# Row maxima turned in one matmul onto 16 partitions, the fine piece one instruction earlier, the last row's end on VectorE

## What was changed

The maxima of a row lie side by side as 16 columns (8 heads times 2 tiles of 128 queries) and are turned by one matmul to 16 partitions of 128 elements, where before two matmuls turned 8 columns each to 8 partitions of 256. The coarse and the fine piece therefore have the shape 16x128, and each DMA reads 16 pieces of 256 bytes in place of 8 of 512. VectorE issues the fine piece ahead of the second logits of step 1, not behind them. For the last row of each layer (`last()`) GpSimd has no work: TensorE forms the denominators directly from both key tiles of `probs`, and VectorE multiplies, splits and adds the residual; ScalarE takes the last rows' `gated_hi` ahead of the output of the row before.

```diff
...
         return not isinstance(self.turns, int) or 0 <= self.off < ROWS
+
+    def last(self):
+        return isinstance(self.turns, int) and self.off == ROWS - 1
...
         gate_tanh = sb("gate_tanh", [P, 4, HG, TOK], f32)
-        row_max = sb("row_max", [P, 2, TT, HEADS], f32)
-        coarse = sb("coarse", [HEADS, 2, TOK], f16)
-        fine = sb("fine", [HEADS, 2, TOK], f16)
+        row_max = sb("row_max", [P, 2, HEADS * TT], f32)
+        coarse = sb("coarse", [HEADS * TT, 2, P], f16)
+        fine = sb("fine", [HEADS * TT, 2, P], f16)
         probs = sb("probs", [P, 2, HEADS, TT, TOK], f32)
...
         av_bank, den_bank = bank("av_bank"), bank("den_bank")
-        shift_ps = pb[0:HEADS, 0, :]
+        shift_ps = pb[0:HEADS * TT, 0, 0:P]
...
                 r = s.plus(-5)
-                if r.active():
+                if r.active() and not r.last():
                     b = r.ring(2)
...
                 r = s.plus(-3)
-                if r.active():
+                if r.active() and not r.last():
                     key_sum(r, 0)
...
                 r = s.plus(-5)
-                if r.active():
+                if r.active() and not r.last():
                     i = r.ring(2)
...
                 r = s.plus(-4)
-                if r.active():
+                if r.active() and not r.last():
                     b = r.ring(2)
...
                 r = s.plus(-3)
-                if r.active():
+                if r.last():
+                    pool.sem_inc(sum_ready, 2)
+                elif r.active():
                     key_sum(r, 1)
...
                 act.activation(qk_f32[m][:, b], ps[:, :, :], ACT.Copy, scale=scale).then_inc(qk_f32_ready[m], 1)
+
+            def high_gated(r):
+                if r.active():
+                    b = r.ring(2)
+                    act.wait_ge(gated_ready, r.count(1, 1))
+                    wait(act, out_psum, r.plus(-2).count(1, 1))
+                    act.activation(gated_hi[:, b], gated[:, b], ACT.Copy).then_inc(gated_hi_ready, 1)
...
                     act.activation(x_hi[:, i], x_norm[:, i], ACT.Copy).then_inc(x_hi_ready, 1)
+                if not s.active():
+                    high_gated(s.plus(-4))
                 r = s.plus(-5)
...
                         op.then_inc(stats_ready, 1)
-                r = s.plus(-4)
-                if r.active():
-                    b = r.ring(2)
-                    act.wait_ge(gated_ready, r.count(1, 1))
-                    wait(act, out_psum, r.plus(-2).count(1, 1))
-                    act.activation(gated_hi[:, b], gated[:, b], ACT.Copy).then_inc(gated_hi_ready, 1)
+                if s.active():
+                    high_gated(s.plus(-4))
                 if s.active():
...
                                                   in1=bias_q[:, h, t, :], scale=1.0 / FINE, scalar=-3.0e38,
-                                                  op0=ALU.add, op1=ALU.max, accum_out=row_max[:, i, t, place(h):place(h) + 1])
+                                                  op0=ALU.add, op1=ALU.max, accum_out=row_max[:, i, TT * place(h) + t:TT * place(h) + t + 1])
                 op.then_inc(max_done, 1)
...
+            def last_gated(r):
+                b = r.ring(2)
+                dve.wait_ge(avg_ready, r.count(1, 1))
+                dve.wait_ge(recip_ready, r.count(1, 1))
+                dve.tensor_tensor(gated[:, b].rearrange("p g t -> p (g t)"), avg[:, :, :].rearrange("p g t -> p (g t)"),
+                                  recip[:, :], ALU.mult).then_inc(gated_ready, 1)
+                dve.wait_ge(out_psum, r.plus(-2).count(1, 1))
+                dve.wait_ge(gated_lo_ready, r.plus(-1).count(1, 1))
+                dve.wait_ge(gated_hi_ready, r.count(1, 1))
+                dve.tensor_tensor(gated_lo[:, b], gated[:, b], gated_hi[:, b], ALU.subtract).then_inc(gated_lo_ready, 1)
+
+            def last_residual(r):
+                i = r.ring(2)
+                dve.wait_ge(res_in[i], r.lap(2, 16, 16))
+                dve.wait_ge(y_ready, r.plus(-1).count(1, 1))
+                dve.wait_ge(out_left, r.count(1, 1))
+                dve.tensor_tensor(y[:, i], y[:, i], attn[:, i], ALU.add).then_inc(y_ready, 1)
+
             def slot(s):
...
                         maxima(s.plus(-1), step)
+                    if step == 1 and s.plus(-2).active():
+                        fine_shift(s.plus(-2))
                     if step == 3 and s.plus(-4).active():
...
                         logits(r, h)
-                    if step == 1 and s.plus(-2).active():
-                        fine_shift(s.plus(-2))
                     r = s.plus(-4)
...
                             turn_reciprocal(r)
+                        if step == 4 and r.last():
+                            last_gated(r)
+                    r = s.plus(-5)
+                    if step == 4 and r.last():
+                        last_residual(r)
...
                 op.then_inc(av_psum, 1)
-                pe.wait_ge(sum_ready, r.count(2, g + 1))
+                if not r.last():
+                    pe.wait_ge(sum_ready, r.count(2, g + 1))
                 if g == 0:
                     wait(pe, den_left, r.plus(-1).count(1, 1))
-                for j in range(4):
-                    op = pe.matmul(den_bank[HC * j:HC * (j + 1), g, :], ones[:, :], probs_sum[:, g, j, :],
-                                   start=True, stop=True)
+                parts = [probs[:, r.ring(2), 4 * g:4 * (g + 1), t, :] for t in range(TT)] if r.last() else [probs_sum[:, g]]
+                for t, part in enumerate(parts):
+                    for j in range(4):
+                        op = pe.matmul(den_bank[HC * j:HC * (j + 1), g, :], ones[:, :], part[:, j, :],
+                                       start=(t == 0), stop=(t == len(parts) - 1))
                 op.then_inc(den_psum, 1)
...
                 i = r.ring(2)
-                for t in range(TT):
-                    op = pe.transpose(shift_ps[:, t * P:(t + 1) * P], row_max[:, i, t], ident[:, :])
-                op.then_inc(shift_psum, 1)
+                pe.transpose(shift_ps, row_max[:, i], ident[:, :]).then_inc(shift_psum, 1)
```

## The computation

```python
x = x + _L0_conv_ref(_gn(x), ...)
x = x + _L1_conv_ref(_gn(x), ...)

def _L0_conv_ref(in_data, nonbatched_bias, Wq, Wk, Wv, Wg, gating_bias, Wo, bo):
    ...
    logits = jnp.einsum('abhqc,abhkc->abhqk', q, k)      # one row of the grid: 8 heads, 256 x 256
    logits = logits + nonbatched_bias[:, None]           # layer 1 adds a mask over the keys
    weights = jax.nn.softmax(logits, axis=-1)
    wavg = jnp.einsum('abhqk,abhkc->abhqc', weights, v)
    ...
    gate = jax.nn.sigmoid(jnp.einsum('abld,ed->able', in_data, Wg) + gating_bias)
    out = jnp.einsum('able,oe->ablo', gate * wavg, Wo) + bo
```

## Baseline

| | before |
|---|---|
| time, median of 3 runs | 3687.65 us (3685.44 to 3690.11) |
| the profiled execution: time / span | 3685.48 us / 3683.7 us |
| TensorE matmul busy | 3485.9 us (95%) |
| VectorE busy | 3467.2 us (94%) |
| GpSimd busy | 3039.3 us (83%) |
| ScalarE busy | 2892.0 us (79%) |
| chain that ended last, by engine | TensorE 92%, VectorE 2%, DMA 2% |
| TensorE clock granted, mean of the run | 0.993 of full speed |

### Its profile

The page is one execution under the profiler, slowest core; times in us unless marked ns, Lnnn a source line. Parts: engine busy times, 40 slices in busy tenths (PEclk is TensorE's granted clock), DMA queues, the critical chain, the costliest instruction groups (busy, mean ns, idle before and its releaser), DMA issues.

```text
span 3683.7 us, 123322 instructions
## 1 busy us (share of the span) xinstructions
PE 3485.9 (95%) x36360; PEld 2625.5 (71%) x36360; DVE 3467.2 (94%) x11679; ACT 2892.0 (79%) x5393; POOL 3039.3 (83%) x2076
## 2 busy tenths in 40 slices
PE   0699999999999999999969999999999999999997
PEld 0577777777777777777737777777777777777775
DVE  7799999999999999999949999999999999999997
ACT  0588888888888888888847778777778777877875
POOL 3488888888888888888847888888888888888887
PEclk9999999999999999999989999999999999999998
DMA  9555555555555555555535556655666566655663
GB/s 381 148 121 115 115 116 119 116 115 116 117 117 115 117 115 119 115 115 116 114 113 115 117 117 118 120 118 117 118 118 119 117 118 116 122 116 117 118 121 74
DMA packets 454996, 454.09 MB, mean 123 GB/s; under 512 B 43136, under 2 KB 445696, under 8 KB 454416
## 3 DMA queue, kind: packets, MB, share of 16 engines
q1 hardware_dynamic: 247120, 252.90, 38.6%
q10 hardware_dynamic: 207808, 200.33, 19.7%
HBM read 182.39 MB, written 67.24 MB: 68 GB/s over the span
## 4 chain that ended last, share of the span: by engine, by line
PE 92%; DVE 2%; DMA 2%; issue 1%; SPq 1%; POOL 1%; ACT 1%; DVEq 0%; ACTq 0%; POOLq 0%
PE proj_b L769 19%; PE proj_a L769 18%; PE av_bank L796 14%; PE max_bank L780 13%; PE exp_bank L785 12%; PE proj_a L823 9%; PE den_bank L803 6%; PE proj_b L814 2%; DVE stats L613 1%; DMA k_stack<-k_lo 1%; DMA probs<-in_xT 1%; SPq L349 0%; DVE max_bank L683 0%; POOL probs_sum L449 0%; DVE probs L695 0%
## 5 line engine op out<-in xcount | busy, mean ns | idle before, releaser
L683 DVE CUSTOM_DVE_ANT_0 max_bank<-max_bank,bias_q 128x256 f32<-128x256 f32 x4096 | 1647.5, 444 | 147.0 <-PE max_bank L780 124.6
L449 POOL TENSOR_TENSOR probs_sum<-probs 128x1024 f32<-128x1024 f32 x512 | 1208.3, 2360 | 290.8 <-ACT probs L473 154.1
L695 DVE TENSOR_TENSOR probs<-exp_bank,bias_k 128x512 f32<-128x512 f32 x2048 | 1397.1, 682 | 7.5 <-PE exp_bank L785 7.5
L780 PE MATMUL max_bank<-k_stack,q_stack 96*128 96x256 f16 (+1 forms) x4096 | 787.0, 273 | 14.6 <-DMA k_stack<-k_lo 11.7
L785 PE MATMUL exp_bank<-q_stack,k_stack 100*128 100x256 f16 x4096 | 782.2, 272 | 10.2 <-DVE probs L695 7.6
L473 ACT ACTIVATE probs<-probs,mask_bias 128x1024 f32<-128x1024 f32 x512 | 572.8, 1148 | 60.3 <-DVE probs L695 60.2
L683 DVE DVE_READ_ACCUMULATOR2_ANT row_max<- 128x1 f32 x4096 | 580.2, 142 | 0.0
L476 ACT ACTIVATE probs<-probs 128x1024 f32<-128x1024 f32 x512 | 525.2, 1054 | 51.2 <-DVE probs L695 51.2
L796 PE MATMUL av_bank<-probs,v_sb 128*32 128x256 f32 x8192 | 549.1, 385 | 3.1 <-ACT probs L473 1.6
L780 PEld LDWEIGHTS max_bank<-k_stack,q_stack 96*128 96x128 f16 (+1 forms) x4096 | 380.7, 98 | 166.6 <-DVE row_max L683 105.8
L785 PEld LDWEIGHTS exp_bank<-q_stack,k_stack 100*128 100x128 f16 x4096 | 394.2, 97 | 72.9 <-DVE probs L695 12.7
(11 more groups left out here) (134 smaller groups left out, 7064.4 us busy)
## 6 DMA issues: line engine op xcount, KB each, us to landing
q_stack<-q_hi SPq DMA_DIRECT2D x512, 128.0 KB
k_stack<-k_hi SPq DMA_DIRECT2D x512, 128.0 KB
q_stack<-q_lo SPq DMA_DIRECT2D x256, 128.0 KB
k_stack<-k_lo SPq DMA_DIRECT2D x256, 128.0 KB
y<-in_xT ACTq DMA_DIRECT2D x128, 256.0 KB, 2.9
layer_out<-y ACTq DMA_DIRECT2D x128, 256.0 KB, 2.7
y<-layer_out ACTq DMA_DIRECT2D x128, 256.0 KB, 2.9
out<-y ACTq DMA_DIRECT2D x128, 256.0 KB, 3.2
```

Source lines behind the costliest of these rows:

```text
L449: pool.tensor_tensor(probs_sum[:, g], pr[:, :, 0, :], pr[:, :, 1, :], ALU.add).then_inc(sum_ready, 1)
L683: op = dve.tensor_tensor_reduce(out=max_bank[h % 2][:, t, :], in0=max_bank[h % 2][:, t, :], in1=bias_q[:, h, t, :], scale=1.0 / FINE, scal ...
L695: dve.tensor_tensor(probs[:, r.ring(2), h], exp_bank[h % 2][:, :, :], bias_k[:, h], ALU.add).then_inc(logits_ready, 1)
L780: op = pe.matmul(bank_[:, t, :], q[0:n, t * P:(t + 1) * P], k[0:n, :], start=True, stop=True)
```

## Forecast, written ahead of the run

The prediction took TensorE to bound the slots, with VectorE close behind. From 3688 us it took 88 for the slots and 9 for the layer ends, giving about 3590 us, range 3562 to 3645.

## On the chip

The edit saved 2.6% of the run time.

The kernel after the change takes 3591.14 us (median of 4 runs) where the kernel before takes 3687.9 us (4 runs, 3685.44 to 3690.11); the ratio is 0.9735 with a 95% interval of 0.9716 to 0.9754, 2.65% faster. One of the four runs after the change was slow, 11074.84 us at a granted clock of 0.375 of full speed; the ratio is taken from the other three, which lie between 3588.44 and 3591.82 us with a median of 3590.46 us.

What follows compares the result with a forecast made beforehand.

Steps and rivals of the forecast that it cites:

- TensorE bounds the slots: In the slots, the chain of waits runs through TensorE's matmuls almost without a gap; a slot lasts 13.6 us.
- The wait for the fine piece costs 0.26 us a slot and goes: Key projection behind the turning: stands 0.10 us, takes 1.47 us against 1.31; issuing the fine piece earlier should remove 0.26 us.
- One of two turning matmuls is half of the pair's time, 0.15 us: Turning of the maxima on TensorE: the pair takes 0.31 us, one about half, so 0.15 us a slot goes.
- Of 105 us, new waits between TensorE and VectorE eat 15 to 20: Over 256 slots: 0.41 us each, 105 us; VectorE has little slack, so new waits leave 85 to 90 us.
- VectorE's shorter operations save 4 to 5 us at each layer's end, 8 to 10 us in both: Last reciprocal to last output projection: VectorE, some 0.7 us an operation, replaces GpSimd's multiply and split; 8 to 10 us go.
- VectorE could stand still for a late coarse piece: Fine piece ahead of the logits: a late coarse piece from ScalarE costs 50 us more, about 3740 us; slower 0.03.

## Looking back

### Why the prediction was right

The forecast was 3590 us, the time is 3591.14 us. The main cause is a wait on TensorE, which bounds the slots, one slot for each of the 256 rows: its key projection could not begin before VectorE had read the turned maxima out of the PSUM bank that both use. Moving that one VectorE instruction ahead of the logits, with nothing else changed, took the kernel from 3687.38 to 3627.18 us and a slot from 13.605 to 13.367 us, although no engine had less to do. The second cause is the turning itself, 0.21 us in place of 0.31 us on the same engine.

- **"TensorE bounds the slots": right.** After the change a slot is the sum of its matmuls' steps, without a gap, and every slot in the middle of layer 0 lasts 13.26 to 13.27 us, where before they varied from 13.54 to 13.63. TensorE's busy time, 1200.00 of 1200 us, doesn't show this by itself: with the one turning matmul and the narrower pieces alone it read the same while the key projection still waited. VectorE, which is busy almost as long, still idles 0.36 us a slot.
- **"The wait for the fine piece costs 0.26 us a slot and goes": right.** With the order alone changed, the slot lost 0.238 us on average. The wait cost in two places: 0.10 us of standing in the slot that was read (0.08 us on average), and 0.16 us more for the same 12 matmuls behind it (1.47 against 1.31 us). The 0.16 us is an overlap that is lost: a matmul's record lasts 0.27 us, and in a stream the next one starts after 0.11 us.
- **"One of two turning matmuls is half of the pair's time, 0.15 us": mis-sized.** The saving is 0.10 us, as the steps of 0.31 and 0.21 us show. The rest of the pair's time goes with standing behind the denominators, whichever matmul it is that stands there: later in the slot, the pair of logit matmuls behind them takes 0.33 us where the same pair takes 0.22 us elsewhere, before and after the change. That row was to be had before, and would have shown that only 0.10 us belongs to a single turning matmul.
- **"Of 105 us, new waits between TensorE and VectorE eat 15 to 20": right in size, wrong in reason.** The slots gave 86.3 us against the forecast of 85 to 90, but no new wait ate anything: no step of TensorE's chain in the slot is longer than an equal step elsewhere, but for the 0.11 us behind the denominators that was there before. The full sum was too high because of the turning (0.10 in place of 0.15 us, 13 us over 256 slots) and of the mean wait (0.238 in place of 0.26 us, 6 us). The discount for an unnamed loss happened to equal the error of the terms.
- **"VectorE's shorter operations save 4 to 5 us at each layer's end, 8 to 10 us in both": right in sum, in other pieces.** The ends gave 9.4 us, 3.0 in layer 0 and 6.4 in layer 1; the last row's work moved alone gave 8.5 us in the same two stretches. In layer 1 the time from the last reciprocal to the last output projection fell from 6.6 to 3.3 us. Nearly all of that is a wait in GpSimd's fixed order that the forecast didn't name: before, the last multiply stood behind the residual add of the row before, which itself waited for ScalarE, and began 3.26 us after the reciprocal; on VectorE it began after 0.10 us. The operations themselves gained little: the multiply fell from 1.26 to 0.69 us, but the split took 1.30 us on VectorE, not the 0.7 forecast, and 1.15 on GpSimd before. What came on top was not foreseen: the reciprocal came 1.8 us nearer to the last turning (1.7 us with the last row's work moved alone), as the denominators no longer wait for GpSimd's sum, and from the start of the last output projection to the end another 1.3 us went. Of that, 0.57 us is the residual add (0.69 us on VectorE, 1.26 us on GpSimd). The remaining 0.8 us goes with the clock: the last output projection ran wholly at the 1.2 GHz level before (0.63 us a pair of matmuls, granted clock 0.61 of full speed between 3668 and 3684 us), and its first half at the 2.4 GHz level after (0.38 us a pair). The shorter idle time ahead of it, 2.98 for 5.60 us, doesn't account for this: with the last row's work moved alone the idle time was 2.97 us, and the pairs took 0.63 us all the same. These 0.8 us may be luck.
- **In layer 0 the gain was smaller because a store holds the end up, before and after.** The chain there has a store (`layer_out<-y`), 6.73 us before and 5.75 after, whose buffer the last residual load needs. ScalarE issues that load in its fixed order, and the last row's high half comes behind it, so VectorE's early multiply gains nothing there (after the change ScalarE stood 4.67 us for the store). The gain lies behind the store: from its landing to the last output projection the time fell from 6.5 to 3.6 us. The same stretch carries two loads of 2 MB with the next layer's biases, which take 7.9 and 8.2 us to land. Whether these slow the store was not tried.
- **"VectorE could stand still for a late coarse piece": hardly ever.** In the 256 rows after the change VectorE waited twice for it, 1.5 us in all.

The parts are not additive: order alone 0.238 us a slot, one matmul and 16 partitions alone 0.238 us, both 0.342 us. A shorter fine piece is worth 0.13 us a slot only while something waits for it; with the order changed it gives VectorE time that it does not need, and of the 16 partitions only the 0.10 us of the turning matmul still counts.

### What to carry to other kernels

Where two engines are both busy for over 95% of a stretch, look for the instruction of the one that lets the other go on, and move it ahead of work that nobody waits for so urgently: here that gave 60 us without removing anything. Count such a wait with the overlap that is lost behind it, by comparing the stalled group with an equal group elsewhere (1.47 against 1.31 us); a short wait shows only there, and not as idle time. Before an operation is moved to a faster engine, look at what it stands behind in the old engine's order: at the end of layer 1 that was 3.2 us, and the faster operation 0.6 us. Don't halve a pair's time to get one instruction's price; look for the same step behind the same neighbour in another place of the chain.

### What the runs showed of the hardware

- A matmul group behind the denominators' matmuls (f32, 32 columns of the array each) pays 0.11 us, whether it is the f32 turning (0.21 us for one, 0.31 us for two, so 0.10 us for the second) or a pair of f16 logits (0.33 against 0.22 us). What the 0.11 us is was not tried.
- In a stream at full clock a matmul of 256 f16 columns starts 0.11 us after the one before, and its record lasts 0.27 us. So the profile shows a wait as idle time only beyond 0.16 us: with the narrower pieces alone the key projection lost 0.13 us in the slot that was read, and TensorE counted as busy for 1200.00 of 1200 us.
- VectorE's fine piece costs 398 ns for 8 partitions of 256 columns and 266 ns for 16 of 128 behind the logits, 404 and 270 ns ahead of them; if only the columns count and not the partitions, that makes an estimated 1.03 to 1.05 ns a column and some 135 ns fixed. The Trainium skill, "VectorE: DVE Perf Modes", in the section on the TRN2 errata, gives a measured fixed term of about 150 cycles, an estimated 156 ns at its 0.96 GHz and so some 20 ns more, and (N+151)/0.96 ns for an f32 add of two tensors, 691 ns for 512 columns. The last row's residual add measures 692 ns here, and its multiply too.
- The last row's split on VectorE, f32 less f16 into f16, took 1302 ns in both layers, and GpSimd's residual add of the row before ran beside it each time; the two f32 operations of the same size with GpSimd idle took 692 ns. The Trainium skill, "GPSIMD Engine Reference", section "Specifications", says that GpSimd shares its SBUF interfaces with VectorE and that VectorE's instructions with two SBUF inputs contend with it. The trace agrees with that, but the split also differs in its types, and no run here separates the two.
- The first turning came at 133.8 us before and 133.6 with the order alone, and at 135.6 to 135.7 us in the three other kernels. The clock makes the difference: between 123 and 127 us it was granted at 1.00 in the first two, and at 0.57 (the whole change), 0.61 (one turning matmul and 16 partitions alone) and 0.60 (the last row alone) in the others, where a pair of the query projection's matmuls took 0.43 us, the 1.2 GHz level, for 0.22. TensorE had stood idle for 2.4 us just before in these three, and for 2.9 us in the two that kept the full clock; why it fell in the three is not shown.
